# A token-embedding, slice-attention and expert layer: query norms summed on TensorE with constants made in the setup, ScalarE building half of the low one-hot rows behind the attention, and maxima moved ahead of waits

## The edit

1. The sums of squares of each query half are no longer taken from the normalised query (square on ScalarE, reduction on VectorE). They are expanded: TensorE takes the sum weighted by `ln_g`^2 from the squares that it already reads (6 columns for 2 a chunk), and the cross term with `ln_b` from one product with a new 128x16 weight plus a bias row; GpSimd combines them in four operations on 128x16 between the power and the shift of the query; VectorE clamps.
2. The constants for that are made on VectorE in the setup, ahead of the first slice softmax. Two small loads of `ln_g` as a column are added.
3. From iteration 7, ScalarE makes 8 of the 16 low rows (`Abs` of the distance, then `Relu(1-x)`), VectorE the other 8.
4. On VectorE, in slot 1: the second half of the pair maxima moves ahead of the query's scaling; the slice softmax (`att_ssum`, `att_probs`) moves ahead of the last quarter of the key maxima, so ahead of `base`. In slot 0 a quarter of the key maxima moves ahead of `att_sum`.
5. On GpSimd, in slot 1: the product with the unit norms (`q_n`) moves from ahead of `token_deviation` to behind it, still ahead of `wn`.

```diff
             def query_squares(t0, bank=pM):
                 dv.wait_ge(F["ssp"], t0 + 1)
-                V.tensor_scalar(q_ss[:, :], bank[:, 384:384 + H], EPS, None, ALU.add).then_inc(F["ss"], 1)
-
-            def half_squares(t0):
-                dv.wait_ge(F["sq2"], t0 + 1)
-                V.tensor_reduce(q_t2[:, :], q_sq2[:, :, :], AX, ALU.add).then_inc(F["t3"], 1)
-                dv.wait_ge(F["t3"], t0 + 1)
-                V.tensor_scalar(q_ss2[:, :], q_t2[:, :], 1e-24, None, ALU.max).then_inc(F["ss2"], 1)
+                dv.wait_ge(F["un4"], t0)
+                V.tensor_tensor(q_ss[:, :], bank[:, 384:384 + 24 + HS], sums_c[:, :], ALU.add).then_inc(F["ss"], 1)
+
+            def half_norms(t0):
+                dv.wait_ge(F["un4"], t0 + 1)
+                V.tensor_scalar(q_ss2[:, :], q_un[:, :, :].rearrange("p h s -> p (h s)"), 1e-24, None,
+                                ALU.max).then_inc(F["un"], 1)
...
+            def half_norms(t0):
+                rs = q_rs[:, :].unsqueeze(2).broadcast_to([P, H, 2])
+                gp.wait_ge(F["rq"], t0 + 1)
+                G.tensor_tensor(q_un[:, :, :].rearrange("p (c j) s -> p c j s", j=2),
+                                head_sums[:, :, 2:6].rearrange("p c (j s) -> p c j s", s=2),
+                                q_rs[:, :].rearrange("p (c j) -> p c j", j=2).unsqueeze(3).broadcast_to([P, 4, 2, 2]),
+                                ALU.mult).then_inc(F["un1"], 1)
+                gp.wait_ge(F["un1"], t0 + 1)
+                G.tensor_tensor(q_un[:, :, :], q_un[:, :, :], q_ss[:, 24:24 + HS].rearrange("p (h s) -> p h s", s=2),
+                                ALU.add).then_inc(F["un2"], 1)
+                gp.wait_ge(F["un2"], t0 + 1)
+                G.tensor_tensor(q_un[:, :, :], q_un[:, :, :], rs, ALU.mult).then_inc(F["un3"], 1)
+                gp.wait_ge(F["un3"], t0 + 1)
+                G.tensor_tensor(q_un[:, :, :], q_un[:, :, :], b_norm[:, :, :], ALU.add).then_inc(F["un4"], 1)
...
                 if list_on and k == 1:
                     candidates(k, tl)
                 if q_on and k == 1:
-                    unit_halves(t0)
+                    unit_powers(t0)
                 if att and k == 0:
                     slice_weights(b)
                 if att and k == 1:
                     token_deviation(b)
+                if q_on and k == 1:
+                    unit_products(t0)
...
+                if pair_on and sc_on and k == 1:
+                    second_pairs(tp, H // 2, H).then_inc(S["wsecond"], 1)
                 if att and k == 0:
                     att_sub(b)
                 if q_on:
                     query_scaled(t0)
+                if att and k == 1 and not sums_first:
+                    att_smax(b)
+                if list_on:
+                    next_eight(k, HS // 2, HS * 3 // 4)
                 if att and k == 0:
                     att_sum(b)
                     att_rsum(b)
                 if att and k == 1 and not sums_first:
-                    att_smax(b)
+                    att_ssum(b)
+                    att_probs(b)
                 if list_on:
-                    next_eight(k, HS // 2, HS).then_inc(S["second"], 1)
+                    next_eight(k, HS * 3 // 4, HS).then_inc(S["second"], 1)
                 if q_on and k == 0:
-                    half_squares(t0)
+                    half_norms(t0)
                 if list_on:
                     dv.wait_ge(S["second"], tl + 1)
                     V.tensor_scalar(base[k][:, :], best[k][:, :, 0].bitcast(I32), -2 ** IDX, None,
                                     ALU.bitwise_and).then_inc(S["base"], 1)
-                if att and k == 1 and not sums_first:
-                    att_ssum(b)
-                if pair_on:
-                    second_pairs(tp, H // 2 if sc_on and k == 1 else 0, H).then_inc(S["wsecond"], 1)
-                if att and k == 1 and not sums_first:
-                    att_probs(b)
+                if pair_on and not (sc_on and k == 1):
+                    second_pairs(tp, 0, H).then_inc(S["wsecond"], 1)
...
+            V.tensor_tensor(b_two[:, :], b_sb[:, :], b_sb[:, :], ALU.add)
+            V.tensor_tensor(b_sq[:, :], b_sb[:, :], b_sb[:, :], ALU.mult)
+            dv.wait_ge(other_loads, 16 * len(OTHER_LOADS))
+            for n in range(4):
+                V.tensor_tensor(half_c[32 * n:32 * n + 32, 2 + n:3 + n], g_col[32 * n:32 * n + 32, :],
+                                g_col[32 * n:32 * n + 32, :], ALU.mult).then_inc(setup_g, 1)
+            dv.wait_ge(setup_g, 4)
+            V.tensor_tensor(q_1[0:1, :, :], bqg, b_two[0:1, :].unsqueeze(1).broadcast_to([1, H, DH]), ALU.mult)
+            V.tensor_tensor(q_r[:, :, :], wqg[:, :, :], b_two[:, :].unsqueeze(1).broadcast_to([D, H, DH]),
+                            ALU.mult).then_inc(setup_g, 1)
+            dv.wait_ge(setup_g, 5)
+            V.tensor_reduce(rows[:, BGB:ROWS], q_1[0:1, :, :].rearrange("p h (s d) -> p (h s) d", d=HALF), AX,
+                            ALU.add).then_inc(setup_t, 1)
+            V.tensor_reduce(b_half[:, :], b_sq[:, :].rearrange("p (s d) -> p s d", d=HALF), AX, ALU.add)
+            V.tensor_reduce(wgb[:, :], q_r[:, :, :].rearrange("p h (s d) -> p (h s) d", d=HALF), AX,
+                            ALU.add).then_inc(setup_g, 1)
+            dv.wait_ge(setup_g, 6)
+            V.tensor_copy(b_norm[:, :, :], b_half[:, :].unsqueeze(1).broadcast_to([P, H, 2]))
+            split(15, BGB, ROWS)
...
-            def query_sums(t0, bank=pM):
+            def query_sums(k, t0, bank=pM):
+                pe.wait_ge(row_parts, 3)
+                pe.wait_ge(F["ss"], t0)
+                T.matmul(bank[:, 408:408 + HS], x2T[k][:, :], wgb[:, :], start=True, stop=False)
+                row_bias(bank[:, 408:408 + HS], BGB, HS)
                 pe.wait_ge(F["sq"], t0 + 1)
-                pe.wait_ge(F["ss"], t0)
                 for c in range(4):
-                    last = T.matmul(bank[:, 384 + 2 * c:386 + 2 * c], q_sq[:, c, :], half_c[:, :], start=True, stop=True)
+                    last = T.matmul(bank[:, 384 + 6 * c:390 + 6 * c], q_sq[:, c, :], half_c[:, :], start=True, stop=True)
                 last.then_inc(F["ssp"], 1)
...
-            def half_squares(t0):
-                ac.wait_ge(F["q1"], t0 + 1)
-                C.activation(q_sq2[:, :, :].rearrange("p l d -> p (l d)"),
-                             q_1[:, :, :].rearrange("p h d -> p (h d)"), ACT.Square).then_inc(F["sq2"], 1)
...
+            def low_distances(ts):
+                ac.wait_ge(S["t3"], ts + 1)
+                for n in range(LD, LO):
+                    last = C.activation(lo_far[:, n - LD, :], lo_t[:, :], ACT.Abs, bias=lo_minus[:, n:n + 1])
+                last.then_inc(S["far"], 1)
+
+            def low_rows(i, ts):
+                if shared_rows(i):
+                    ac.wait_ge(S["far"], ts + 1 - 2 * (LOOP1 - 2))
                 ac.wait_ge(S["ohlb"], ts + 1)
                 ac.wait_ge(S["sctp"], ts)
                 for n in range(2):
-                    copy(by_half(ohl, n), by_half(ohlb, n)).then_inc(S["ohl"], 1)
+                    if shared_rows(i):
+                        copy(by_half(ohl[:, 0:LD, :], n), by_half(ohlb[:, 0:LD, :], n))
+                        C.activation(by_half(ohl[:, LD:LO, :], n), by_half(lo_far[:, :, :], n), ACT.Relu,
+                                     bias=1.0, scale=-1.0).then_inc(S["ohl"], 1)
+                    else:
+                        copy(by_half(ohl[:, :, :], n), by_half(ohlb[:, :, :], n)).then_inc(S["ohl"], 1)
```

More of the change, by code:

```diff
@@ L31, in tower_program @@
     HI = E // LO
+    LD = 8
     EPS = 1e-5
@@ L52, in tower_program @@
     BQG, BLG, BOUT = 0, INNER, INNER + HM
-    ROWS = BOUT + D
+    BGB = BOUT + D
+    ROWS = BGB + HS
     ctx = ExitStack()
@@ L72, in tower_program @@
         bqcT = sb("bqcT", [P, 4])
-        half_c = sb("half_c", [P, 2])
+        half_c = sb("half_c", [P, 6])
+        g_col = sb("g_col", [P, 1])
+        b_two = sb("b_two", [P, DH])
+        b_sq = sb("b_sq", [P, DH])
+        b_half = sb("b_half", [P, 2])
+        b_norm = sb("b_norm", [P, H, 2])
+        wgb = sb("wgb", [D, HS])
+        sums_c = sb("sums_c", [P, 24 + HS])
         rest = sb("rest", [1, 2, ROWS])
@@ L157, in tower_program @@
         q_sq = sb("q_sq", [P, 4, P])
-        q_ss = sb("q_ss", [P, H])
+        q_ss = sb("q_ss", [P, 24 + HS])
+        q_un = sb("q_un", [P, H, 2])
+        q_ss2 = sb("q_ss2", [P, HS])
         q_rs = sb("q_rs", [P, H])
@@ L161, in tower_program @@
         q_1 = sb("q_1", [P, H, DH])
-        q_sq2 = sb("q_sq2", [P, HS, HALF])
-        q_ss2 = sb("q_ss2", [P, HS])
-        q_t2 = sb("q_t2", [P, HS])
         q_rn = sb("q_rn", [P, HS])
@@ L192, in tower_program @@
         ohlb = sb("ohlb", [P, LO, P], BF16)
+        lo_minus = sb("lo_minus", [P, LO])
+        lo_far = sb("lo_far", [P, LO - LD, P], BF16)
         ohl = sb("ohl", [P, LO, P])
@@ L209, in tower_program @@
```

(75 more changed lines are left out.)

## What the kernel has to compute

```python
h = weight[x]                                   # embedding rows
h = h + attn(layernorm(h))                      # 8 heads, 32 slices, slice softmax over 32
h = h + ffn(layernorm(h))

# ffn, the part that the change touches
q = (x @ Wq.T + bq).reshape(b, s, H, 64)
mu = mean(q); var = mean((q - mu) ** 2)
q = (q - mu) / sqrt(var + 1e-05) * ln_g + ln_b
q0, q1 = q[..., :32], q[..., 32:]
s0 = einsum(l2norm(q0), l2norm(keys0)); s1 = einsum(l2norm(q1), l2norm(keys1))
sc0, ix0 = top_k(s0, 16); sc1, ix1 = top_k(s1, 16)
fs, pos = top_k(all pair sums, 16); w = softmax(fs)
out = sum over the 16 winners of gelu(x . expert_down[fi]) * w * expert_up[fi]
```

## Baseline

| | |
|---|---|
| median of 3 runs | 421.35 us (419.06 to 421.83) |
| profiled execution | 420.17 us, span 418.3 us |
| DVE busy | 327.9 us (78%) |
| PE busy | 284.7 us (68%) |
| POOL busy | 281.9 us (67%) |
| ACT busy | 180.9 us (43%) |
| one iteration of the loop | about 42 us (the masked keys of slot 1 start at 180.97 and 222.83 us) |

### Its profile

How to read it: one execution, slowest core, us unless ns; L and a number is a source line. 1 busy time by engine, 2 the same in 40 slices (tenths; PEclk the granted TensorE clock), 3 DMA queues, 4 the chain that set the end, 5 groups by cost and what they waited for, 6 DMA issues and landing times.

```text
span 418.3 us, 8369 instructions
## 1 busy us (share of the span) xinstructions
PE 284.7 (68%) x2678; PEld 213.4 (51%) x2683; DVE 327.9 (78%) x1452; ACT 180.9 (43%) x392; POOL 281.9 (67%) x316
## 2 busy tenths in 40 slices
PE   0978787885676877688767877887787664632451
PEld 0655554554455655566555655665566543522340
DVE  2783339367889989998999899989998889999830
ACT  1031335243344555455545554655455445442430
POOL 4575277395838784989498859885978688764410
PEclk9999998686899968966998598759896866665566
DMA  5201000000000001100110011001100110100111
GB/s 115 64 25 27 0 2 2 1 1 2 0 2 13 2 2 19 21 2 1 19 19 0 0 19 19 0 0 19 19 0 0 21 19 2 19 6 15 21 20 25
DMA packets 25361, 5.88 MB, mean 14 GB/s; under 512 B 19444, under 2 KB 24821, under 8 KB 25334
## 3 DMA queue, kind: packets, MB, share of 16 engines
q1 hardware_dynamic: 23988, 4.10, 5.6%
q0 software_dynamic: 512, 1.05, 1.0%
q10 hardware_dynamic: 834, 0.40, 0.4%
HBM read 3.44 MB, written 2.10 MB: 13 GB/s over the span
## 4 chain that ended last, share of the span: by engine, by line
DVE 26%; POOL 25%; PE 22%; issue 12%; ACT 11%; DMA 2%; POOLq 0%; DVEq 0%
POOL q_rs L373 6%; POOL keym L407 5%; ACT ohl L1247 5%; DVE best L643 4%; POOL q L377 4%; PE pT L1052 4%; POOL q_rn L394 3%; PE pB L1032 3%; DVE key L713 2%; DVE ohlb L767 2%; POOL cand L359 2%; ACT y L1327 2%; DVE ohw L759 2%; PE pQ L1065 2%; DMA h_all<-tok_dram,ids_sb 2%
## 5 line engine op out<-in xcount | busy, mean ns | idle before, releaser
L1052 PE MATMUL pT<-ohl,ohw 128*32 128x64 f32 x1024 | 49.6, 373 | 36.9 <-ACT ohl L1247 36.9
L1052 PEld LDWEIGHTS pT<-ohl,ohw 128*32 128x32 f32 x1024 | 44.5, 178 | 41.9 <-issue 28.2
L407 POOL TENSOR_TENSOR keym<-key,keylt 128x1024 f32<-128x1024 f32 x16 | 37.6, 2352 | 34.8 <-DVE keylt L652 34.8
L394 POOL TENSOR_TENSOR q_rn<-q_ss,mhalf_c 128x16 f32<-128x16 f32 x16 | 46.9, 2930 | 5.6 <-DVE q_ss L703 5.6
L1247 ACT ACTIVATE ohl<-ohlb 128x1024 f32<-128x1024 bf16 x32 | 31.9, 1045 | 33.3 <-DVE ohlb L767 33.3
L373 POOL TENSOR_TENSOR q_rs<-q_ss,mhalf_c 128x8 f32<-128x8 f32 x16 | 33.1, 2067 | 10.6 <-DVE q_ss L697 10.6
L377 POOL TENSOR_TENSOR q<-q_r,b_sb 128x512 f32<-128x512 f32 x16 | 23.1, 1444 | 24.1 <-DVE q_r L708 24.1
L1094 PE MATMUL pS<-kb,q_nT 64*128 64x128 f32 x256 | 26.0, 361 | 13.5 <-DVE q_r L708 12.8
L648 DVE MAX8 best<-keym 128x8 f32<-128x64 f32 x256 | 35.1, 209 | 0.0
L643 DVE MAX8 best<-key 128x8 f32<-128x64 f32 x256 | 33.9, 209 | 0.5 <-issue 0.5
L359 POOL TENSOR_TENSOR cand<-rel 128x128 int32<-128x128 int32 (+4 forms) x80 | 32.3, 439 | 1.3
(11 more groups left out here) (205 smaller groups left out, 779.6 us busy)
## 6 DMA issues: line engine op xcount, KB each, us to landing
scratch<-sct SPq DMA_DIRECT2D x64, 16.0 KB, 1.9
wacc<-scratch SPq DMA_DIRECT2D x16, 64.0 KB, 1.8
out_dram<-res SPq DMA_DIRECT2D x16, 64.0 KB, 1.6
wqT_sb<-ffn_wqT_dram ACTq DMA_DIRECT2D x1, 256.0 KB
wx_sb<-wx_dram SPq DMA_DIRECT2D x1, 256.0 KB
h_all<-tok_dram,ids_sb POOLq DMA_INDIRECT x16, 2.6
wout_sb<-woutT_dram SPq DMA_DIRECT2D x1, 256.0 KB
wfxT_sb<-wfxT_dram SPq DMA_DIRECT2D x1, 256.0 KB
```

The costliest lines, as they stand in the source:

```text
L394: G.tensor_tensor(q_rn[:, :], q_ss2[:, :], mhalf_c[:, :], ALU.pow).then_inc(F["rn"], 1)
L407: G.tensor_tensor(keym[:, :, :], key[:, :, :], keylt[:, :, :], ALU.mult).then_inc(S["mask"], 1)
L1052: last = T.matmul(pT[32 * j:32 * j + 32, c * GRP * LO:(c + 1) * GRP * LO], ohw[:, :, first:P:P // GRP], ohl[:, :, first:P:P // GRP].rearra ...
```

## Expected

DVE was taken as the loop's bound, 38.6 us of a 42 us iteration. Loop +5, iteration 1 -0.7, setup -1.5 and behind the attention -3.5 summed to near -1, shaded down to 419 us, range 410 to 426.

## Measured

Run time went up by 1.9%.

The changed kernel takes 429.5 us (median of 4, 428.39 to 437.66) beside 420.2 us for the kernel before (417.6 to 421.83). The ratio is 1.0191, 95% interval 1.0137 to 1.0245: slower, by about 8 us; the execution of 437.66 us is a slow one, well apart from the other three, and the ratio leaves such executions out. The forecast was 419 us, 410 to 426.

A forecast was written before the change was run, and what follows sets the result against it.

The forecast's parts named there:

- which two orders would cost: Slot 1: slice softmax ahead of base idles DVE about 1.7 us; q_n ahead of wn makes sums and logits 1.4 us later.
- the loop's loss: Loop: the two orders outweigh the savings, leaving about 1 us of loss an iteration, +5 us over five iterations.
- shading the sum down: Whole sum: near -1 us, lowered a little more to 419 us because the loop's loss was the shakiest term.
- a gain of 2.3 us an iteration: Loop, DVE: q_t removed, most of the q_rs wait gone, 0.4 us hidden by moved maxima; about 2.3 us an iteration.
- a price of the two orders: Loop, slot 1: the softmax and q_n orders give back the 2.3 us gain, leaving about 1 us of loss an iteration.
- slot 0 gives back 0.9 us: Loop, slot 0: maxima begin nearly 2 us late; savings there leave about 1 us of loss an iteration.
- the setup and the drain: Setup: constants take about 5 us within a 5.47 us wait, -1.5 us in all; behind the attention: 4.8 us saved, 3.5 counted.
- 0.7 was put down: Iteration 1 of the loop, without a scatter: gains 0.7 us.

## Review

### Why the prediction was wrong

**The main cause of the outcome.** The change bundles work taken away with two changes of order in slot 1, and the orders cost more than the work gave. With slot 1's order on VectorE and GpSimd put back, and everything else of the change kept, the kernel took 413.9 us, a ratio of 0.981 to the kernel before; as changed it took 429.5 us, 1.019. So the orders cost about 3.8%, and what is left of the change gains 1.9%. In the loop the orders cost 3.4 us an iteration (44.6 beside 41.3 us), and what is left gains 0.5 (41.8 before).

**Right: which two orders would cost, and how they begin.** The prediction said that the slice softmax ahead of `base` makes the candidates late, and that `q_n` ahead of `wn` makes the next query late. Both are in the trace. `base` (from which GpSimd makes the candidates) starts 3.3 us behind the query's scaling, where it started 2.1 us behind it before, and VectorE waits 1.98 us for the candidates in each iteration. The forecast was 1.7, though its own figures, 2.6 us of GpSimd's work less 1.1 us of VectorE's, give 1.5; only some 0.7 us of VectorE's work was left. `wn`, the weights that TensorE transposes next, came 1.8 us later (forecast: 1.4). Each order costs without the other: the new order on VectorE, put into the kernel before, gave 425.5 us beside 420.4, a ratio of 1.0142 that is only just clear of 1 (1.0005 to 1.0279); `q_n`'s new place, with VectorE's order as before, gave a ratio of 1.0065 where the same kernel without it had 0.9814.

**Wrong: the size of the loop's loss.** The prediction had 1 us an iteration; it was 2.85 us (44.63 beside 41.78), 11.4 us over four iterations where the sum had 5 us for five. This term makes most of the miss, and shading the sum down because it was the shakiest one went the wrong way. The term had two halves: a gain of 2.3 us an iteration "if nothing else moves", and a price of the two orders that turned it into a loss of 1, so about 3.3. With the orders put back, and nothing else, the gain was 0.5 us, not 2.3: this is the half that failed. The price, 3.4 us, came out near 3.3, but by luck, as the largest parts of it were not in the forecast's chain. Reading both traces from the start of slot 1's masked keys (`keym` on GpSimd), the lateness of the changed kernel along that chain grows like this:

| point | before | after | late by |
|---|---|---|---|
| clamp `candc` starts | 10.35 | 11.12 | 0.8 |
| `key` ends | 12.98 | 14.49 | 1.5 |
| next tokens' `x` ends | 17.04 | 18.43 | 1.4 |
| slot 0's sums reach DVE | 21.28 | 24.05 | 2.8 |
| next `keym` of slot 1 | 41.9 | 44.3 | 2.4 |

(Iterations from 180.97 us before and from 225.51 us after.) The forecast had 0.6 at the clamp, 1.4 at the sums and nearly 2 at the maxima behind them, and then took back 0.9. Three durations that it left as they were had changed, and the last two make the difference:

- `key` took 1.78 us, not 1.21. It now runs while TensorE does the scatter, but little of this reached `x`, which starts 0.8 us late, as late as the clamp: the steps between `key` and `x` ran shorter.
- `x` took 0.94 us, not 0.35, which takes its lateness from 0.8 to 1.4 us. GpSimd's `q_n` started at 242.82 us and ended at 243.87, `x` ended at 243.94. With `q_n` back in its old place `x` took 0.35 us. The Trainium skill, GPSIMD Engine Reference, section 1 (Specifications), lists GpSimd's SBUF interfaces as shared with VectorE, with contention when VectorE runs an instruction in a 2-port mode or with two SBUF inputs; the trace agrees in that `x` ends as `q_n` ends. Not every operation of GpSimd does this: `x` of the other slot started 0.5 us into the power `q_rn` (2.91 us) and took 0.35 us.
- TensorE's clock, which takes the lateness from 1.4 to 2.8 us. TensorE was done at 241.0 us, and `x` came 3 us later. The granted clock, 1.00 from 241.0 to 242.5 us, was 0.50 behind that idle time, which is 1.2 GHz, and the eight matmuls of the query took 1.92 us; before, with 0.34 us of idle time, it was 1.00 and they took 1.16 us. That happened in all four iterations of the changed kernel and in none of slot 0's queries before. From the transpose of `x` to the last sum it was 5.5 us, for 4.1 before; with both orders back, and so the new product in it, it was 4.2 at full clock, so the new product is not what made it long. The prediction moved TensorE's work later but left its length as it was. The Trainium skill, TensorE: Matmul & The Clock Gate, section "What's actually happening", says that the default state is throttled and that activity releases the throttle; the traces agree, in that the granted clock rose from 0.50 to 1.00 during the scatter (237.5 to 241.0 us) and was 0.50 again behind the 3 us without work. The idle time alone does not decide: with only VectorE's order put back, a query behind 1.38 us of it ran at 0.50 and one behind 1.40 us at 1.00, and with only `q_n` put back, one behind 2.28 us ran at 1.00.

Both orders end in the same chain (candidates, `x`, query, sums). Whether their costs simply add is not settled: `q_n`'s new place costs 2.6% with VectorE's order as before, but with VectorE's new order, putting `q_n` back gave one execution of 421 us and three of 430 to 435.

**Wrong: slot 0 gives back 0.9 us.** In the iteration of the table it gave back 0.3. The reduction of 0.68 us and the wait of 0.42 us for the exponentials are gone, but slot 0's `base` took 1.05 us instead of 0.17: it is now ready while GpSimd's product `a_sw` runs (258.30 to 259.35 us; `base` ends at 259.38). `base` took 0.97 to 1.05 us in all four iterations, each time ending as `a_sw` did, like `x` with `q_n`.

**Wrong: the setup and the drain.** The setup's constants took 6 us (32.52 to 38.57 us), not 5, so the wait of 5.47 us is used up and `att_smax` starts 0.2 us late; the first masked keys start 0.6 us early, not 1.5. The part behind slot 1 of iteration 6 was to give 3.5 us and lost 1.4, although VectorE's work there fell from 86.3 to 81.9 us, much as forecast (4.8). The forecast took VectorE as 94% busy there; that holds from 340 to 365 us of the kernel before (23.5 of 25 us), but over the whole part it was 77% (86.3 of 111.9 us), so less work was not simply less time. Most of the miss is again the orders: with slot 1's order as before on both engines this part took 109.5 us, 2.4 less than the 111.9 of the kernel before. Iteration 6's slot 1 still has the new orders, and there 1.5 us were lost. In iteration 7 VectorE waited 2.40 us for the candidates (0.45 before), the reduction that had hidden them being gone, and 1.70 us for ScalarE's `y`. What the shared low rows gave could not be resolved: without them the ratio was 1.0208, with them 1.0191, intervals of 0.009 and 0.011 wide. On the last chain ScalarE's eight distances (2.44 us, for its half of the low rows) are just as long as what VectorE does meanwhile, and from the low row's arrival to the scatter it is 3.8 us instead of 4.1.

**Not predicted, and good:** iterations 1 and 2 gained 3.0 us, where 0.7 was put down; and with the order of slot 1 as before, the iteration is 41.27 us, 0.5 us shorter than before. The two reductions taken off VectorE are 1.36 us of its work there, but its busy time over four iterations fell only from 153.6 to 152.0 us: the clamp of the norms, which now follows GpSimd's operations, took 0.62 us on average instead of 0.18, and up to 1.39 us where it ran beside GpSimd's product `a_sw` and ended with it. The waits that went (for `q_rs` and the exponentials) were replaced by waits for the candidates (1.7 us) and longer ones for the sums (2.6 us, 1.0 before).

**What the clock costs, and what stays open.** With `q_n` in its new place and VectorE's order as before, two of the traced iterations had their slot 0 query at full clock and took 42.5 and 41.7 us; the two with it at reduced clock (0.50 and, on average, 0.71) took 43.6 and 43.9 us. Behind nearly equal idle time (1.38 and 1.40 us) VectorE waited 1.99 us for the sums at reduced clock and 0.42 us at full clock. With both orders back, all queries of slot 0 at full clock, it was 41.3 us. By this, an estimate from one trace each, about half of what `q_n`'s place costs is the clock, and the rest is `x`, `wn` and what follows from them; no kernel held the clock fixed. The moved pair maxima were not tried apart from the slice softmax, slot 0's new order was not undone, and why `key` took longer was not tested.

### What to carry to other kernels

Before moving work ahead of an instruction, look at who waits for that instruction's result on another engine and how much work is left on this one until the answer is needed: here the answer took 2.6 us and only 0.7 us was left to do. Work removed from between the question and the answer (a reduction of 0.7 us) shortens that cover too, so it gains less than its length. An operation of GpSimd that is off the chain is best placed in GpSimd's own wait (2 us behind `q_rn`), not beside the short VectorE instruction that TensorE is waiting for. When a chain makes TensorE idle, look at the granted clock behind the gap before you cost the matmuls: here the same eight took 1.16 us or 1.92 us. And time one kernel with only the orders put back before judging the work taken away: it was worth 1.9% here, hidden under a loss of 3.8%.

### What the runs showed of the hardware that was not expected

A VectorE instruction on SBUF data that starts while GpSimd runs a two-input product can last until that product ends: 0.94 us instead of 0.35 for 128x128, and 1.05 us instead of 0.17 for 128x16, where the length has nothing to do with its size. `x` beside `q_n` did so in 8 of 8 cases in the loops of two kernels (0.94 or 1.06 us, ending 0.07 or 0.08 us behind the product). Beside GpSimd's power `q_rn` it took 0.35 us.

Slot 1's 128x1024 `key` on VectorE was the longer, the more of it overlapped TensorE's scatter, whose operands are strided reads of SBUF. In the loop it took 1.20 or 1.21 us when the scatter began 1.12 us or more into it or behind it, 1.37 to 1.43 us at 0.89 to 1.10 us, 1.61 and 1.66 us at 0.58 and 0.59 us, 1.63 and 1.74 us at 0.46 us, and 1.70 to 1.90 us in 11 of the 12 cases in which the scatter had begun before it (1.51 us in the one where it had begun 1.86 us earlier). Slot 0's, with no scatter beside it, took 1.21 to 1.44 us, so the scatter is not all there is to it. That is a correlation over these traces; no kernel was made for it.
